# A ring of six quads for the spread rows, read from the scratch without row copies

## The diff under test

`copy` and its tensor go. `spread` reads each quad from the scratch itself, in two transfers, one for each half of the partitions, each with one source of 8 KB read 64 times. The rows stand in a ring of six quads (24 rows of 512 columns by 128 partitions) instead of five, so quad q of tile k takes the place of the quad six before it and waits for that one's layer-2 products. SyncE's order changes: the first quad of k+1 is issued ahead of the sides of k+2, the other four behind the store and repeat of k+3 So the sides of k+2 are issued behind quads 1 to 4 of k and quad 0 of k+1. At the start the top weights are loaded ahead of the store of tile 1, and the pair products of tile 1 come behind layer 1 of tile 0, not ahead of it (VectorE and ScalarE alike). `contract0` begins when the first of the two pair products is ready.

```diff
--- before.py
+++ after.py
@@ -19,12 +19,13 @@
 PAIR_ROWS = BLOCKS * OWN_ROWS
 L0_TAIL = (BLOCKS - 1) * OWN_ROWS
 REPEATS = 3
-COPIES = 16
+PAIR_PIECES = (0, 4)
 SCRATCH_ROWS = OWN_ROWS + REPEATS * FIELDS
 CHUNKS = 20
 PAIRS = CHUNKS // 2
 QUAD = 4
 QUADS = CHUNKS // QUAD
+QUAD_RING = 6
 GATHER = 128
 GATHERS = OWN_ROWS * SAMPLES // GATHER
 GATHERED_RING = 4
@@ -108,7 +109,7 @@
         left_sb = sb("left_sb", [128, 2, COLS])
         right_sb = sb("right_sb", [128, 2, SPREAD, COLS])
         gathered = sb("gathered", [GATHER, GATHERED_RING, GATHERS, DIM])
-        x0_rows = sb("x0_rows", [128, CHUNKS, COLS])
+        x0_rows = sb("x0_rows", [128, QUAD_RING, QUAD, COLS])
         kept = sb("kept", [128, KEPT_RING, 2, COLS])
         high = sb("high", [128, HIGH_RING, 2, COLS], f32r)
         low = sb("low", [128, LOW_RING, 2, COLS], f32r)
@@ -124,8 +125,6 @@
         spare_ps = ps("spare_ps", [128, 1, COLS])
 
         x0t = nc.dram_tensor("x0t", (TILES, SCRATCH_ROWS * SAMPLES, DIM), f32, kind="Internal").ap()
-
-        x0c = nc.dram_tensor("x0c", (TILES, COPIES, QUADS, QUAD * COLS), f32, kind="Internal").ap()
 
         s_ids = sem("ids_loaded")
         s_index = sem("index_ready")
@@ -141,9 +140,8 @@
         s_gathered = [sem(f"rows_gathered{n}") for n in range(GATHERED_RING)]
         s_written = sem("rows_written_to_scratch")
         s_repeated = sem("rows_repeated")
-        s_copied = [sem(f"row_copies_written{n}") for n in range(4)]
         s_sides = [sem(f"sides_loaded{n}") for n in range(2)]
-        s_x0 = [sem(f"x0_rows_spread{q}") for q in range(QUADS)]
+        s_x0 = [sem(f"x0_rows_spread{r}") for r in range(QUAD_RING)]
         s_left = sem("left_in_psum")
 
         s_prod = {la: sem(f"products{la}_ready") for la in (0, 1, 2)}
@@ -181,6 +179,9 @@
                 return passing_ps[:, slot(PASSING, PASSING_RING, k, (la, j)), :, :]
             return kept[:, slot(KEPT, KEPT_RING, k, (la, j)), :, :]
 
+        def rows_of(k, first, end):
+            return x0t[k, first * SAMPLES:end * SAMPLES, :].rearrange("r d -> (r d)")
+
         def high_of(k, la, j):
             return high[:, slot(SPLIT, HIGH_RING, k, (la, j)), :, :]
 
@@ -195,9 +196,6 @@
 
         @block.sync
         def _(sp):
-            def rows_of(k, first, end):
-                return x0t[k, first * SAMPLES:end * SAMPLES, :].rearrange("r d -> (r d)")
-
             def store(k):
 
                 n = k % GATHERED_RING
@@ -212,13 +210,6 @@
                 after, once = rows_of(k, OWN_ROWS, SCRATCH_ROWS), rows_of(k, 1, OWN_ROWS)
                 sp.dma_start(bass.AP(after.tensor, after.offset, [[piece, 16], [FIELDS * COLS, REPEATS], [1, piece]]),
                              bass.AP(once.tensor, once.offset, [[piece, 16], [0, REPEATS], [1, piece]])).then_inc(s_repeated, 16)
-
-            def copy(k):
-
-                for a in range(2):
-                    start = rows_of(k, QUAD * a, SCRATCH_ROWS)
-                    quads = bass.AP(start.tensor, start.offset, [[0, COPIES // 2], [2 * QUAD * COLS, QUADS], [1, QUAD * COLS]])
-                    sp.dma_start(x0c[k, COPIES // 2 * a:COPIES // 2 * (a + 1), :, :], quads).then_inc(s_copied[k % 4], 16)
 
             def sides(k):
 
@@ -234,18 +225,23 @@
 
             def spread(k, q):
 
-                if k > 0:
-                    sp.wait_ge(s_prod[2], PAIRS * (k - 1) + 2 * q + 2)
+                if k >= TILES:
+                    return
+                tile, quad = divmod(QUADS * k + q - QUAD_RING, QUADS)
+                if tile >= 0:
+                    sp.wait_ge(s_prod[2], PAIRS * tile + 2 * quad + 2)
                 if q == 0:
-                    sp.wait_ge(s_copied[k % 4], 2 * 16 * (k // 4 + 1))
-                copies = x0c[k, :, q, :].unsqueeze(1)
-                sp.dma_start(x0_rows[:, QUAD * q:QUAD * (q + 1), :].rearrange("p c s -> p (c s)"),
-                             copies.broadcast_to([COPIES, 128 // COPIES, QUAD * COLS])).then_inc(s_x0[q], 16)
+                    sp.wait_ge(s_written, 16 * (k + 1))
+                r = (QUADS * k + q) % QUAD_RING
+                for a in range(2):
+                    h = 2 * QUAD * q + QUAD * a
+                    sp.dma_start(x0_rows[HALF * a:HALF * (a + 1), r, :, :].rearrange("p c s -> p (c s)"),
+                                 rows_of(k, h, h + QUAD).unsqueeze(0).broadcast_to([HALF, QUAD * COLS])).then_inc(s_x0[r], 16)
 
             sp.dma_start(index_sb[:, :], ids).then_inc(s_ids, 16)
             sp.dma_start(base_sb[:, :], base).then_inc(s_ids, 16)
             sp.dma_start(w0_sb[:, :, :].rearrange("p c s -> p (c s)"), w0_fwd).then_inc(s_w0, 16)
-            rev = x0_rows[0:PAIR_ROWS, :, :].rearrange("p c s -> p (c s)")[:, 0:SPREAD * SIZE]
+            rev = x0_rows[0:PAIR_ROWS, 0, :, :].rearrange("p c s -> p (c s)")[:, 0:SPREAD * SIZE]
             sp.dma_start(rev, w0_rev).then_inc(s_w0, 16)
             sp.dma_start(columns_sb[:, :], columns).then_inc(s_columns, 16)
             sp.dma_start(split_stage[1], w1_split).then_inc(s_wsplit, 16)
@@ -254,34 +250,30 @@
             sp.dma_start(w_whole[2][:, :, :].rearrange("p c s -> p (c s)"), w2_whole).then_inc(s_wwhole, 16)
             store(0)
             repeat(0)
-            copy(0)
             sides(0)
             sp.wait_ge(s_w0_ready, 1)
             for q in range(QUADS):
                 spread(0, q)
-            store(1)
-            repeat(1)
-            copy(1)
-            sides(1)
             sp.dma_start(top1_sb[0:HALF, 0, :], w_top1[HALF:SIZE, :]).then_inc(s_top, 16)
             sp.dma_start(top1_sb[HALF:SIZE, 0, :], w_top1[0:HALF, :]).then_inc(s_top, 16)
             sp.dma_start(top1_sb[:, 1, :], w_top1[SIZE:2 * SIZE, :]).then_inc(s_top, 16)
             sp.dma_start(top1_dense_sb[:, :], w_top1[2 * SIZE:, :]).then_inc(s_top, 16)
             sp.dma_start(top2_sb[:, :, :], w_top2.rearrange("(m p) n -> p m n", p=128)).then_inc(s_top, 16)
             sp.dma_start(dense_sb[:, :], dense).then_inc(s_top, 16)
-            store(2)
-            repeat(2)
-            copy(2)
+            for k in (1, 2):
+                store(k)
+                repeat(k)
+                if k == 1:
+                    sides(1)
             for k in range(TILES):
+                spread(k + 1, 0)
                 if k + 2 < TILES:
                     sides(k + 2)
                 if k + 3 < TILES:
                     store(k + 3)
                     repeat(k + 3)
-                    copy(k + 3)
-                if k + 1 < TILES:
-                    for q in range(QUADS):
-                        spread(k + 1, q)
+                for q in range(1, QUADS):
+                    spread(k + 1, q)
             sp.wait_ge(s_yr, len(BATCHES))
             sp.dma_start(out.rearrange("b one -> one b"), y_sb[:, :]).then_inc(s_stored, 16)
             sp.wait_ge(s_stored, 16)
@@ -332,12 +324,13 @@
 
                 if k >= TILES:
                     return
-                pe.wait_ge(s_prod[0], 2 * (k + 1))
                 if k >= 2:
                     pe.wait_ge(s_z[2], k - 1)
                 z = bank("xk", k)
                 for c in range(SPREAD):
                     rows = PAIR_ROWS if c < SPREAD - 1 else L0_TAIL
+                    if c in PAIR_PIECES:
+                        pe.wait_ge(s_prod[0], 2 * k + PAIR_PIECES.index(c) + 1)
                     last = nc.tensor.matmul(z, w0_sb[0:rows, c, :], right_sb[0:rows, k % 2, c, :],
                                             start=(c == 0), stop=(c == SPREAD - 1))
                 last.then_inc(s_mm[0], 1)
@@ -470,8 +463,9 @@
         def _(dve):
             def product(k, la, j):
 
+                at = QUADS * k + j // 2
                 if la == 1 and j % 2 == 0:
-                    dve.wait_ge(s_x0[j // 2], 16 * (k + 1))
+                    dve.wait_ge(s_x0[at % QUAD_RING], 2 * 16 * (at // QUAD_RING + 1))
                 if j == 0:
                     dve.wait_ge(s_z[la - 1], 3 * k + 3 if la == 1 else 3 * k + 2)
                 if KINDS[la][j] == "D":
@@ -487,7 +481,8 @@
                     elif before:
                         dve.wait_ge(*low_done(*before))
                 xk = bank("xk", k).unsqueeze(1).broadcast_to([128, 2, COLS])
-                nc.vector.tensor_tensor(product_of(k, la, j), x0_rows[:, 2 * j:2 * j + 2, :], xk, ALU.mult).then_inc(s_prod[la], 1)
+                rows = x0_rows[:, at % QUAD_RING, 2 * (j % 2):2 * (j % 2) + 2, :]
+                nc.vector.tensor_tensor(product_of(k, la, j), rows, xk, ALU.mult).then_inc(s_prod[la], 1)
 
             def subtract(k, la, j):
 
@@ -505,7 +500,7 @@
                 if k >= TILES:
                     return
                 dve.wait_ge(s_left, k + 1)
-                for a, b in ((0, 4), (4, SPREAD)):
+                for a, b in zip(PAIR_PIECES, (*PAIR_PIECES[1:], SPREAD)):
                     right = right_sb[0:PAIR_ROWS, k % 2, a:b, :]
```

(6 more changed lines are left out.)

## The computation

```python
x0 = xk = e                                     # (1024, 39, 16), gathered from 39 tables
for idx, (W, b) in enumerate(params):           # W: (39, 39 or 64, 128)
    z = jnp.einsum('bhd,bkd,hks->bsd', x0, xk, W) + b[None, :, None]
    z = jax.nn.relu(z)
    if idx != n_layers - 1:
        half = z.shape[1] // 2
        xk = z[:, :half, :]
        direct.append(z[:, half:, :])
    else:
        direct.append(z)
z = jnp.sum(jnp.concatenate(direct, axis=1), axis=-1)
h = jnp.concatenate([z, dense_ctx], axis=1)
h = jnp.maximum(h @ W_top1 + b_top1, 0.0)
h = jnp.maximum(h @ W_top2 + b_top2, 0.0)
y = h @ W_top3
```

## Where the time went without the edit

| | us |
|---|---|
| median of 3 runs | 1444.95 (1443.39 to 1448.65) |
| profiled execution: time | 1452.6 |
| profiled execution: span | 1450.8 |
| TensorE busy | 1294.5 (89%) |
| VectorE busy | 1122.0 (77%) |
| GpSimd busy | 999.7 (69%) |
| ScalarE busy | 678.0 (47%) |
| packets of the hardware queue | 75.3% of 16 transfer engines' span |

### One profiled run, no edit

The page is one execution under the profiler, slowest core; times in us unless marked ns, Lnnn a source line. Parts: engine busy times, 40 slices in busy tenths (PEclk is TensorE's granted clock), DMA queues, the critical chain, the costliest instruction groups (busy, mean ns, idle before and its releaser), DMA issues.

```text
span 1450.8 us, 12596 instructions
## 1 busy us (share of the span) xinstructions
PE 1294.5 (89%) x4188; PEld 787.8 (54%) x4188; DVE 1122.0 (77%) x964; ACT 678.0 (47%) x774; POOL 999.7 (69%) x612
## 2 busy tenths in 40 slices
PE   0279999999999999999999999999999999999998
PEld 0046555655556555555655555555655665555556
DVE  1178898888886988888895987798888688878881
ACT  1044555544455554445553544554543455545542
POOL 6447877777786777778875777876777677654551
PEclk9779999999999999999999999999999999999998
DMA  7858888877888688889888588887788788776640
GB/s 207 216 165 216 211 209 191 199 198 196 196 218 207 148 198 201 200 208 220 218 189 201 154 202 206 208 196 192 198 203 200 194 192 189 197 196 173 140 102 1
DMA packets 79234, 274.06 MB, mean 189 GB/s; under 512 B 11055, under 2 KB 21039, under 8 KB 56000
## 3 DMA queue, kind: packets, MB, share of 16 engines
q1 hardware_dynamic: 68928, 270.61, 75.3%
q0 software_dynamic: 10240, 2.64, 1.7%
HBM read 270.58 MB, written 31.26 MB: 208 GB/s over the span
## 4 chain that ended last, share of the span: by engine, by line
PE 29%; DMA 27%; DVE 20%; POOL 10%; issue 9%; ACT 3%; SPq 2%; ACTq 0%; DVEq 0%; POOLq 0%
DMA right_sb<-x0t 22%; DVE kept L490 10%; PE z_ps L362 7%; POOL low L311 5%; PE z_ps L370 5%; PE z_ps L384 5%; POOL gathered L300 4%; PE z_ps L371 4%; DVE passing_ps L490 4%; PE z_ps L341 4%; DVE low L500 3%; DMA x_rows<-x0c 2%; ACT high L576 2%; DVE right_sb L510 2%; DMA x0t<-gathered 1%
## 5 line engine op out<-in xcount | busy, mean ns | idle before, releaser
L311 POOL TENSOR_TENSOR low<-kept,high 128x1024 fp32r<-128x1024 f32 x288 | 690.4, 2399 | 370.9 <-ACT high L576 342.1
L490 DVE TENSOR_TENSOR kept<-x_rows,z_ps 128x1024 f32<-128x1024 f32 x448 | 534.8, 1213 | 66.0 <-DMA x_rows<-x0c 33.8
L370 PE MATMUL z_ps<-high,w_high 128*128 128x512 f32 x960 | 423.5, 441 | 56.0 <-ACT high L576 55.4
L576 ACT ACTIVATE high<-kept 128x1024 fp32r<-128x1024 f32 x288 | 305.2, 1060 | 319.7 <-DVE kept L490 183.2
L384 PE MATMUL z_ps<-low,w_high 128*128 128x512 f32 x960 | 364.8, 460 | 48.0 <-POOL low L311 48.0
L371 PE MATMUL z_ps<-high,w_low 128*128 128x512 f32 x960 | 391.1, 407 | 0.0
L300 POOL DMA_INDIRECT gathered<-in_table,index_sb x320 | 309.2, 966 | 63.9 <-issue 49.2
L362 PE MATMUL z_ps<-kept,w_whole 128*128 128x512 f32 (+1 forms) x640 | 309.0, 600 | 5.0 <-DVE kept L490 5.0
L500 DVE TENSOR_TENSOR low<-passing_ps,high 128x1024 fp32r<-128x1024 f32 x192 | 233.8, 1218 | 90.4 <-ACT high L576 46.0
L370 PEld LDWEIGHTS z_ps<-high,w_high 128*128 128x128 f32 x960 | 189.7, 198 | 166.5 <-issue 72.7
L384 PEld LDWEIGHTS z_ps<-low,w_high 128*128 128x128 f32 x960 | 181.4, 196 | 178.8 <-issue 92.5
(11 more groups left out here) (22 smaller groups left out, 152.5 us busy)
## 6 DMA issues: line engine op xcount, KB each, us to landing
x_rows<-x0c SPq DMA_DIRECT2D x160, 1024.0 KB, 11.8
right_sb<-x0t SPq DMA_DIRECT2D x32, 1792.0 KB
x0c<-x0t SPq DMA_DIRECT2D x64, 320.0 KB
left_sb<-x0t SPq DMA_DIRECT2D x96, 80.0 KB
x0t<-x0t SPq DMA_DIRECT2D x32, 234.0 KB, 3.0
gathered<-in_table,index_sb POOLq DMA_INDIRECT x320, 8.3
x0t<-gathered SPq DMA_DIRECT2D x32, 80.0 KB
kept<-in_w_split SPq DMA_DIRECT2D x1, 1024.0 KB, 10.5
```

What stands on the lines that cost most here:

```text
L311: nc.gpsimd.tensor_tensor(low_of(k, la, j), product_of(k, la, j), high_of(k, la, j).bitcast(f32), ALU.subtract).then_inc(s_low_gpsimd[la], 1)
L370: nc.tensor.matmul(z, w_high[la][0:p, 2 * i + n, :], moving, start=(j == 0 and n == 0), stop=False)
L490: nc.vector.tensor_tensor(product_of(k, la, j), x0_rows[:, 2 * j:2 * j + 2, :], xk, ALU.mult).then_inc(s_prod[la], 1)
L576: nc.scalar.activation(high_of(k, la, j), product_of(k, la, j), ACT.Copy).then_inc(s_high[la], 1)
```

## Expected

The prediction took the transfer engines, full with spreads and sides, to bound the steady loop, unchanged per tile. From 1445 us it took 4 us at the start and 2 to 4 us for late quads: about 1437.5 us, range 1418 to 1470.

## On the chip

New time over old: 1.0040, so close to no change.

The changed kernel took 1450.9 us (median of 18 runs, 1444.89 to 1455.05) against 1444.71 us before (18 runs): a ratio of 1.0040, 95% interval 1.0028 to 1.0052. It is about 6 us slower; the forecast was 7 us faster.

A forecast was written before the change was run, and what follows sets the result against it.

The forecast's parts named there:

- The loop: Steady tiles: spreads and sides, 7152 KB per tile, fill the 16 transfer engines for about 34 us; the change leaves that sum alone.
- The step that failed: Steady tiles: bytes timed at the busy stretch's 217 GB/s, with nothing added for five more transfer instructions per tile.
- The copies: Row copies, 640 KB per tile, run in slack: nothing gained per steady tile; three sets fewer at the start, 9 us.
- The start: Layer 2 of tile 0 begins near 98 us, not 102.47: 9 us less copies, 5 us more for one quad, 4 us gained.
- The late quads: Stalls on quads that arrive late in some tiles would be lost, a gain of 2 to 4 us.
- The other side: Slower case: 16 engines share one 8 KB source; 5% of 24 us spreads, 31 tiles, about 1475 us; chance of slower 0.27.

## Looking back

### Why the prediction was wrong

The forecast was 1437.5 us, faster by 0.5%; the kernel took 1450.9 us, slower by 0.4% (1.0040, interval 1.0028 to 1.0052). That is inside the range of 1418 to 1470 us, but on the other side.

**The main cause** is the form of the two transfers that now bring a quad, each listing 64 partitions in a row. Before, one transfer listed the partitions as 16 groups of 8, and in that form without the copies the changed kernel takes 0.9927 of before; the halves in a row take 1.0040. With the two transfers kept but each listed as 16 groups of 4, the groups' sources only 256 bytes apart and all else that costs as changed, the kernel took 1424.7 us, 0.9863 of before (0.9836 to 0.9889): 1.8 points, or some 26 us, better than the change as made. The mean 8 KB packet took 578 ns for 606, and the loop of one tile 41.93 us for 42.76. With sources apart in both forms the difference is 1.2 points (0.9996 and 0.9881), so that is the form alone; up to 0.4 points more come from the one source that the halves in a row read (1.0040 and 0.9996).

**The loop was read rightly.** The forecast said that spreads and sides fill the transfer engines and that the landing of the sides sets the pace. In the changed kernel the 8.06 us from landing to the next spread are what they were, and all of the 0.38 us that a tile lost in the traces lies between the first spread and the landing of the sides. When the spreads were made fast, with all 128 partitions listed in one transfer, the sides landed before ScalarE asked for them, and the time fell to 1388 to 1391 us (0.964).

**The step that failed** is the one that took the bytes at a fixed 217 GB/s and so put down nothing for splitting each spread in two: "nothing for five more transfer instructions per tile". Two transfer instructions for one do not cost by themselves: two transfers of 16 groups of 4 (0.9863) beat one of 16 groups of 8 (0.9927). What costs is which partitions one transfer lists and how: all 128 in a row took 0.9638, and the same in two halves of 64, with a source for every partition in both, 0.9996. And 217 GB/s was no ceiling of the engines: with 128 in a row they moved 308 GB/s in a window inside the spreads. It was the rate of one form of transfer, and the change put another form in its place. The 8 KB packet took, by form: 309 ns in the median with 128 partitions in a row (mean 334 to 343), and in the mean 574 to 578 ns with two times 16 groups of 4, 580 to 589 ns with 16 groups of 8 (before among them), 595 to 606 ns with two times 64 in a row. A busy share of 1.02 says only that packets were always under way.

**The copies** were sized rightly. The forecast took nothing for them in a steady tile, as they run in slack, and 9 us at the start. One transfer of 16 groups of 8 took 1.0008 of before with the copies and 0.9927 without: 0.8%, or 12 us. In the traces of these two kernels, one of each, the sides of tile 3 landed 9.96 us later with the copies (137.84 us for 127.88), those of tile 31 12.00 us later: some 2 us in 28 steady tiles, 0.07 us in each. So the change gained some 12 us by dropping the copies, most of it at the start, and lost some 16 us by the form that came with it: from 0.9927 for one transfer of 16 groups of 8 to 1.0040.

**The start** was sized at 4 us. Layer 2 of tile 0 began 7.5 us earlier (94.94 us for 102.47), and the sides of tile 3 landed 6.73 us earlier. It was the mechanism as said: with the old order put back they landed at 137.46 us for 131.39, and with the new order but the copies put back at 137.84 us, so order and copies had to go together. At the end of the run that order cost only 0.2% (1.0063 against 1.0040), which the intervals don't resolve, so how much of the lead survives is open.

**The late quads** were credited 2 to 4 us. VectorE's waits for them, 33.8 us in all before, are gone from the traces with six places. Yet with the copies kept, ring of six, new order and all, the kernel took 1.0008 of before: in the total nothing can be seen of it.

**The other side was named with the wrong reason.** The forecast's way to a slower kernel was that all engines read one source, at a price that made it about 1475 us, above the forecast's own range. With one source read 128 times in one transfer the time was 0.9636; with 128 sources it was 0.9638. In 16 groups of 8, sources 256 bytes or 14 KB apart gave 0.9927 and 0.9926. Only for the halves of 64 in a row did a source for every partition give 0.9996 for 1.0040, a small effect with a single pair behind it, a third of what the form makes.

**Why the form counts** was not traced: the records don't say which engine wrote which partition.

### What to carry to other kernels

When the transfer engines look full, divide bytes by packets' time before calling it the ceiling: here 8 KB from one source took 334 ns in the mean with 128 partitions in a row and 606 ns with two times 64. Write wide loads as one transfer with the 128 partitions outermost on both sides, and time any grouping or halving of them by itself before building copies, rings or orders around it. In this kernel that is not yet done: its halves need different rows, and the two fast kernels gave one half or both the wrong ones. A source for each partition with the right rows would need them to stand so in the scratch, and what writing them there costs was not measured. A lead of 6.7 us won at the start was used up by 0.4 us a tile after some 18 tiles.

### What the runs showed of the hardware

- A load of 8 KB to each of 128 partitions in one transfer listed as 128 in a row: 309 ns per packet in the median, whether all read one source or each its own. In the mean that is 334 and 343 ns. As 16 groups of 8: 580 to 589 ns in the mean. In halves of 64 in a row: 595 to 606 ns, in halves of 16 groups of 4: 574 to 578 ns.
- Sixteen engines reading one 8 KB source cost nothing that can be seen at that speed: 0.9636 against 0.9638 with 128 sources.
- The queue's time to issue a spread followed the form too: 319 to 320 ns with 128 in a row, 514 to 515 ns with 16 groups of 8 (lowest and median of each trace).
